# A graph network block: last group of four pairs, count blocks on VectorE, degrees first, node features read back earlier

**Profiler page.** One profiled execution on the slowest core, in us unless ns is written; L12 is line 12 of the kernel. 1 busy time (PEld: TensorE's weight loads), 2 busy tenths in 40 slices (PEclk: granted clock), 3 DMA queues, 4 the chain that ended last, 5 costly groups with the idle time before them and its releaser, 6 DMA issues.

```text
span 721.1 us, 12802 instructions
## 1 busy us (share of the span) xinstructions
PE 537.1 (74%) x4224; PEld 249.0 (35%) x4233; DVE 525.8 (73%) x1182; ACT 392.7 (54%) x714; POOL 387.5 (54%) x409
## 2 busy tenths in 40 slices
PE   4655667787787878787687887778788066689996
PEld 2312233333333333333343333333334043344443
DVE  5664589889889879889788979977788233454283
ACT  2341366766666666666666766766667065343200
POOL 8926666666666666666666666666661122125400
PEclk9555899999999999999899999999999569789999
DMA  8777789998997897897897998798776310000021
GB/s 234 237 260 211 230 234 272 266 268 238 268 257 233 269 266 217 264 262 220 267 261 228 261 249 252 221 234 274 234 221 212 123 38 1 0 1 0 2 88 56
DMA packets 58147, 142.89 MB, mean 198 GB/s; under 512 B 10238, under 2 KB 30202, under 8 KB 58070
## 3 DMA queue, kind: packets, MB, share of 16 engines
q0 software_dynamic: 25120, 102.91, 48.0%
q1 hardware_dynamic: 20838, 21.46, 9.9%
q10 hardware_dynamic: 12112, 17.57, 9.1%
HBM read 119.31 MB, written 12.39 MB: 183 GB/s over the span
## 4 chain that ended last, share of the span: by engine, by line
PE 44%; DVE 20%; issue 14%; ACT 7%; another core or an unknown queue 6%; DMA 5%; ACTq 1%; SPq 1%; DVEq 1%; POOL 0%; POOLq 0%
PE psum L1387 9%; PE psum L1285 7%; PE psum L1279 6%; PE psum L1261 6%; DVE side L1007 5%; PE psum L1250 4%; PE psum L1270 3%; DVE side L1004 3%; PE psum L1356 3%; ACT side L674 2%; DVE hot L995 2%; DMA work<-in_edge_attr 2%; ACT side L682 2%; DVE work L1007 2%
## 5 line engine op out<-in xcount | busy, mean ns | idle before, releaser
L553 POOL DMA_INDIRECT side<-node_table,src_c x234 | 235.0, 1004 | 127.2 <-remote 52.8
L674 ACT ACTIVATE side<-key_no,less_key 128x320 bf16<-128x320 f32 x314 | 159.0, 555 | 6.2 <-DVE less_key L970 2.0
L1285 PE MATMUL psum<-side,hot 128*32 128x128 f32 x1404 | 128.1, 290 | 36.4 <-issue 36.3
L682 ACT ACTIVATE side<-side,one_f 128x640 bf16<-128x640 bf16 x157 | 128.8, 820 | 14.5 <-remote 8.2
L1279 PE MATMUL psum<-side,hot 128*32 128x512 f32 x468 | 134.4, 643 | 0.8 <-DVE side L1007 0.5
L1261 PE MATMUL psum<-side 128*128 128x320 bf16 x314 | 72.9, 314 | 60.4 <-issue 52.0
L991 DVE TENSOR_TENSOR side<-node_no,slow_c 128x256 bf16<-128x256 f16 x157 | 66.3, 422 | 70.0 <-remote 66.4
L553 POOL DMA_INDIRECT work<-node_table,src_c x80 | 80.6, 1007 | 60.9 <-issue 32.4
L1007 DVE TENSOR_TENSOR side<-side,psum 128x768 f32<-128x768 f32 x117 | 110.6, 945 | 0.0
L1285 PEld LDWEIGHTS psum<-side,hot 128*32 128x32 f32 x1404 | 74.2, 114 | 68.8 <-issue 66.8
L1250 PE MATMUL psum<-w2s,radial 123*128 123x384 bf16 x314 | 82.5, 347 | 12.3 <-DMA radial<-xw 5.0
(11 more groups left out here) (192 smaller groups left out, 717.6 us busy)
## 6 DMA issues: line engine op xcount, KB each, us to landing
radial<-xw ACTq DMA_DIRECT2D x48, 180.0 KB
xw<-rc_rows SPq DMA_DIRECT2D x18, 360.0 KB
side<-node_table,src_c POOLq DMA_INDIRECT x234
sum_rows<-stage SPq DMA_DIRECT2D x212, 16.0 KB
sum_rows<-zeros_bf SPq DMA_DIRECT2D x1, 2688.0 KB, 15.6
node_table<-work ACTq DMA_DIRECT2D x8, 320.0 KB, 5.5
side<-sum_rows ACTq DMA_DIRECT2D x10, 256.0 KB, 4.9
xw<-in_x SPq DMA_DIRECT2D x1, 2304.0 KB
```

Source lines behind the costliest of these rows:

```text
L553: g.indirect_dma_start(out=rows[i % SLOT_PAIRS][:, j, :], out_offset=None, in_=node_table, in_offset=bass.IndirectOffsetOnAxis(ap=src_c[:, ...
L674: a.activation(key_off[:, b, j, :], key_no[:, :], ACT.Abs, bias=less_key[:, t:t + 1]).then_inc(L["key_off_made"], 1)
L682: a.activation(key_hot[:, b, :, :], key_off[:, b, :, :], ACT.Relu, bias=one_f[:, :], scale=-1.0).then_inc(L["key_hot_made"], 1)
L1285: last = mm(bank[b][(2 + j) * SPAN:(3 + j) * SPAN, k * C:(k + 1) * C], hot[:, i % HOTS, j, 1 + k, :], rows[s][:, j, 4 * C:5 * C], start=fi ...
```

**Timings so far.**

| what | value |
|---|---|
| median of 3 runs | 722.88 us |
| profiled execution, its own time | 722.93 us |
| its span in the profile | 721.1 us |
| busy, share of the span | PE 74%, VectorE 73%, ScalarE 54%, GpSimd 54% |
| mean granted TensorE clock | 0.901 of full speed |
| chain that ended last, by engine | PE 44%, DVE 20%, issue 14%, ACT 7%, DMA 5% |
| node features read back (2,304 and 196 KB), issued at | 549.71 and 550.18 us |
| last sum of the edge loop copied out by ScalarE, start | 558.21 us |

**Computes.**

```python
s_j = silu(s_j @ W1 + b1) @ W3 + b3
edge_basis = rbf * cutoff @ W2 + b2
s1, s2, s3 = split(s_j * edge_basis)
v_msg = v_j * s1[:, :, None] + s3[:, :, None] * edge_attr1[:, None, :]
x = x + segment_sum(concat([v_msg, s2]), dst)          # first sum, over the edges
x_j = x[src]
v = v @ U;  v_V = v @ V;  norm = norm(v_V)
h = silu(concat([norm, s]) @ Wu1 + bu1) @ Wu2 + bu2
s1, s2, s3 = split(h)
v = v * s1;  scal = dot(v, v_V) + s3
x = x + segment_sum(concat([v, scal]), dst)            # second sum, over the edges
out = layernorm(x_in + x)
```

**Patch.**

`LG` = 157 // 3 = 52 groups, of which the last has four pairs; every loop over groups runs to `LG`. The base of entry 53 in the tables is that of entry 52. All ten count blocks are turned by VectorE. The degrees of all blocks are computed ahead of the first transpose, each as soon as its count block is turned. The node features are read behind the store of the eighth group from the end, the weights of the node stage behind that of the sixth.

```diff
+    LG = PAIRS // GP
...
+        def group_of(pair):
+            return min(pair // GP, LG - 1)
+        def pairs_by(n):
+            return PAIRS if n == LG - 1 else GP * (n + 1)
...
             def store_sums(first, r_after, coef_after):
-                for n in range(NG):
+                for n in range(LG):
...
-                    if first and n == NG - 8:
+                    if first and n == LG - 8:
+                        load_x()
+                    if first and n == LG - 6:
                         load_weights()
-                    if first and n == NG - 4:
-                        load_x()
...
-            act.wait_ge(L["basis_made"], PAIRS)
-            act.wait_ge(L["counts_taken"], NG)
-            for w in range(1, NW, 2):
-                a.copy(countsT[:, 0, w, :], counts[:, w, 0:NPAD]).then_inc(S["counts_split"], 1)
+            act.wait_ge(L["counts_taken"], LG)
...
-            v.tensor_copy(base_f, lower[0][:, 0:NG]).then_inc(S["base_made"], 1)
+            v.tensor_copy(base_f[:, LG:NG], base_f[:, LG - 1:LG].to_broadcast((1, NG - LG))).then_inc(S["base_made"], 1)
...
-            for w in range(0, NW, 2):
+            for w in range(NW):
                 v.tensor_copy(countsT[:, 0, w, :], counts[:, w, 0:NPAD]).then_inc(S["counts_split"], 1)
...
             def add_up(i):
-                n, b, s = i // GP, 4 + i // GP % 2, i % SLOT_PAIRS
-                first = i % GP == 0
+                n, b, s = group_of(i), 4 + group_of(i) % 2, i % SLOT_PAIRS
+                first = i == GP * n
...
-                    if i % GP == 1 or i % GP == 0 and i == PAIRS - 1:
-                        if i >= GP:
-                            combine(i // GP - 1)
-                combine(NG - 1)
+                    if i >= GP and i == GP * group_of(i) + 1:
+                        combine(group_of(i) - 1)
+                combine(LG - 1)
...
             def degrees(w):
-                if w == 0:
-                    pe.wait_ge(S["counts_split"], NW)
+                pe.wait_ge(S["counts_split"], w + 1)
...
+            for w in range(NW):
+                degrees(w)
             turn_x1(0)
             for w in range(NW):
                 if w + 1 < NW:
                     turn_x1(w + 1)
                 vectors(w)
-                degrees(w)
```

More of the change, by code:

```diff
@@ L395, in store_sums @@
             def store_sums(first, r_after, coef_after):
-                for n in range(NG):
+                for n in range(LG):
                     into = nodes_of(n)
-                    if n == NG - 1:
+                    if n == LG - 1:
                         sp.sem_inc(S["bases_read"], 1)
@@ L427, in _ @@
                 sp.sem_inc(S["pass_seen"], 1)
-                sp.wait_ge(L["stored"], 64 * NG)
+                sp.wait_ge(L["stored"], 64 * LG)
                 sp.wait_ge(L["products_made"], 2 * PAIRS)
@@ L436, in _ @@
                 sp.wait_ge(L["summed"], PAIRS)
[L437 to L441, removed]
+                sp.wait_ge(L["shift_made"], LG)
+                sp.wait_ge(L["copied"], LG)
+                sp.wait_ge(L["combined"], LG)
+                sp.wait_ge(L["sums_taken"], LG)
+                sp.wait_ge(L["counts_taken"], LG)
                 sp.wait_ge(L["table_step"], TABLE_STEPS)
@@ L685, in take_sums @@
             def take_sums(n):
-                act.wait_ge(L["summed"], min(PAIRS, GP * (n + 1)))
+                act.wait_ge(L["summed"], pairs_by(n))
                 a.copy(total[:, :], bank[4 + n % 2]).then_inc(L["copied"], 1)
@@ L720, in key_pass @@
                 behind = (PAIRS - GP - 4) // GP + 1
-                for n in range((PAIRS - GP - 2) // GP + 1, NG):
+                for n in range((PAIRS - GP - 2) // GP + 1, LG):
                     if n - behind >= 1:
@@ L725, in key_pass @@
                     take_sums(n)
-                for n in range(behind, NG):
+                for n in range(behind, LG):
                     take_total(n)
@@ L730, in _ @@
             with more_passes(act), act.Fori(0, EXTRA) as r:
-                act.wait_ge(L["counts_taken"], NG)
-                act.wait_ge(L["combined"], NG)
+                act.wait_ge(L["counts_taken"], LG)
+                act.wait_ge(L["combined"], LG)
                 a.copy(total[:, :], zeros_bf[:, 0:1].to_broadcast((P, 4 * C))).then_inc(S["carry_zeroed"], 1)
@@ L735, in _ @@
                 key_pass(False)
-            act.wait_ge(L["stored"], 64 * NG)
+            act.wait_ge(L["stored"], 64 * LG)
             act.wait_ge(S["ld_weights"], 48)
@@ L937, in _ @@
             while far < NG:
-                then(v.tensor_tensor(lower[1][:, 0:NG], lower[0][:, 0:NG], lower[0][:, far:far + NG], ALU.min))
+                into = lower[1][:, 0:NG] if 2 * far < NG else base_f
+                then(v.tensor_tensor(into, lower[0][:, 0:NG], lower[0][:, far:far + NG], ALU.min))
                 lower.reverse()
                 far *= 2
-            v.tensor_copy(base_f, lower[0][:, 0:NG]).then_inc(S["base_made"], 1)
+            v.tensor_copy(base_f[:, LG:NG], base_f[:, LG - 1:LG].to_broadcast((1, NG - LG))).then_inc(S["base_made"], 1)
             table_vec(5)
@@ L1020, in add_counts @@
                 at = dve.snap(base_reg, min_val=0, max_val=LAST_BASE)
-                dve.wait_ge(L["counted"], min(PAIRS, GP * (n + 1)))
+                dve.wait_ge(L["counted"], pairs_by(n))
                 if n:
@@ L1047, in message_pass @@
                         piece_steps(i)
-                    if i % GP == 0:
+                    if i % GP == 0 and i // GP < LG:
                         shifts(i // GP)
@@ L1051, in message_pass @@
                         add_counts((i - 1) // GP - 1)
-                for n in range((PAIRS - 2) // GP, NG):
+                for n in range((PAIRS - 2) // GP, LG):
                     add_counts(n)
@@ L1064, in _ @@
                 dve.wait_ge(L["key_off_made"], 2 * PAIRS)
-                dve.wait_ge(L["sums_taken"], NG)
+                dve.wait_ge(L["sums_taken"], LG)
                 dve.wait_ge(L["summed"], PAIRS)
@@ L1085, in _ @@
             dve.wait_ge(L["basis_made"], PAIRS)
-            dve.wait_ge(L["counts_taken"], NG)
-            for w in range(0, NW, 2):
+            dve.wait_ge(L["counts_taken"], LG)
+            for w in range(NW):
                 v.tensor_copy(countsT[:, 0, w, :], counts[:, w, 0:NPAD]).then_inc(S["counts_split"], 1)
@@ L1254, in count @@
             def count(i):
-                n, b = i // GP, 6 + i // GP % 2
+                n, b = group_of(i), 6 + group_of(i) % 2
+                first = i == GP * n
                 pe.wait_ge(L["src_hot_made"], i + 1)
                 pe.wait_ge(L["key_hot_made"], i + 1)
-                if i % GP == 0 and n >= 2:
+                if first and n >= 2:
                     pe.wait_ge(L["counts_taken"], n - 1)
@@ L1261, in count @@
                     last = mm(bank[b][:, 0:KEYS], src_hot[:, i % 2, j, :], key_hot[:, i % 2, j, :],
-                              start=(i % GP == 0 and j == 0), stop=True, skip_group_check=True)
+                              start=(first and j == 0), stop=True, skip_group_check=True)
                 last.then_inc(L["counted"], 1)
@@ L1280, in add_up @@
                        start=first, stop=True, skip_group_check=True)
-                if i % GP == 1 or first and i == PAIRS - 1:
+                if i == GP * n + 1:
                     carry(n)
@@ L1318, in _ @@
             with more_passes(pe), pe.Fori(0, EXTRA) as r:
-                pe.wait_ge(L["counts_taken"], NG)
-                pe.wait_ge(L["sums_taken"], NG)
+                pe.wait_ge(L["counts_taken"], LG)
+                pe.wait_ge(L["sums_taken"], LG)
                 pe.wait_ge(L["products_made"], 2 * PAIRS)
```

**Effect.** Run time went down by 1.7%.

The changed kernel takes 711.63 us (median; 705.92 to 713.0), the kernel before 722.62 us beside it. The ratio is 0.9832, with a 95% interval of 0.9803 to 0.986: about 11 us, or 1.7%, faster. The profiled execution after took 713.13 us, at the upper end of these times; its span is 711.3 us, so the two traces are 9.8 us apart where the medians are 11.0.

A forecast was written before the change was run, and what follows sets the result against it. A serial chain at the hand-over from edge loop to node stage, with no engine full, was taken as the bound; 6.5 + 5.9 - 2 + 2.8 + 1 - 1, about 13 us gained, gave 709.5 us, likely 704.5 to 715.5.

The forecast's parts named there:

- Stores: End of edge loop: one store round fewer and earlier node features put ScalarE's reads 6.5 us earlier, near 563.
- The two terms with a price: Before ScalarE's first read: one store round gone, 2.93 us, and node features out of the store's queue, about 3 us.
- Count blocks: Before the first transposed copy: 5.89 us leave ScalarE; VectorE does ten instead of five, 4.2 us in idle time.
- the 1 us set aside for collisions: On VectorE at the hand-over: 1 us taken off the summed gain for collisions.
- Degrees: Before the first block: thirty matmuls, 7 to 12 us from 561.6, may hold the first transpose and take back about 2 us.
- Blocks: First four node blocks: 0.7 us leaves each as the degrees move ahead, 2.8 us.
- 1 for the clock: First node block: an already busy TensorE may run it at the higher clock, about 1 us gained.
- The way to slower: Edge loop: 2.5 MB of node features compete with gathers, 10 us; at worst about 725 us; slower by over 0.5%, chance 0.03.
- The sum, 13 us: Whole hand-over: 6.5 + 5.9 - 2 + 2.8 + 1, less 1 for collisions on VectorE, about 13 us gained.

**Why the prediction came out right in sign and size, and what it missed.**

The main cause of the 11 us is the hand-over from the edge loop to the node blocks: measured from the last copy of the loop's sums, ScalarE copies the first transposed block 9.7 us sooner (12.94 us instead of 22.61), as its five count blocks (5.7 us), a store round and the node features in front of the stores are out of its way. That the degrees moved ahead bring anything is not shown. With them alone put back between the blocks the first transposed copy came 1.2 to 2.3 us sooner, the blocks up to the fifth took 2.6 us more and the later stretch of the gates 2.4 us less, at a higher clock; that kernel took 707.65 us (702.6 to 710.4) against 711.63 (705.92 to 713.0), and the intervals overlap.

- **Stores, foretold as 6.5 us up to ScalarE's first read.** The read moved from 569.60 to 563.01 us; 5.73 us of that lie behind the last copy of sums, and 0.86 us are an edge loop that ended sooner. The two terms with a price, 2.93 us for the store round and about 3 for the features, give 5.9 us, and the longer last group takes from that: 6.5 was more than they allow, and that the read stood near 563 us was in part luck. The features are read five groups earlier by their entries (49 and 44), not six. With the node features alone read late again, the store behind them took 5.80 us and the first read came 3.2 to 3.4 us later than in the two traces of the changed kernel: the foretold 3 us, though whether the queue or the full DMA engines held that store is not separated. The kernel before needs 2.5 us more than that (10.25 us to the first read against 7.71), which goes with the store round that is gone (foretold 2.93 us); that round was not put back by itself. With the features late the kernel took 710.0 us, no more than the changed kernel, as the degrees held the first block anyway.
- **Count blocks, foretold as 5.9 us off ScalarE.** With them and the degrees put back, the first copy came 5.67 us later than with the degrees alone put back, and the kernel took 713.14 instead of 707.65 us. On VectorE the ten blocks fell into idle time, as foretold: done at 564.09 us, it then waited 2.20 us for the first read of the sums, so the 1 us set aside for collisions there did not come.
- **Degrees, foretold to hold the first transpose until 569 to 574 us and take back about 2.** It started at 570.68 us; against the kernel with the degrees between the blocks, the first copy lost 1.2 to 2.3 us.
- **Blocks, foretold as 2.8 us, 0.7 in each of the first four, and 1 for the clock.** The total of 3.6 us is near, the split is wrong. From the first block's matmuls to the second's it was 4.68 us before and 1.73 after: removed degrees and the higher clock together give 2.95 us there. The later blocks gained almost nothing: 2.52 us each before, 2.57, 2.35 and 2.35 after. With the degrees gone from TensorE, a ring of VectorE's addition and GpSimd's residual sets the pace, which the sum had not looked for: GpSimd must be done with a buffer before VectorE fills it again. The chain of waits of the changed kernel shows it, 2.35 us from one GpSimd addition to the next:

```profile
576.46 1.29 POOL xw L579
577.96 0.58 DVE side L1105
578.81 1.28 POOL xw L579
```

- **The step that failed: the clock was followed only into the first block.** The prediction counted 1 us of gain from an already busy TensorE, and nothing for the stretch of the gates, from the first norm transposes to the second messages. Between the later blocks the degree matmuls had stood in TensorE's waits for the gates, two of them here in the timeline of the kernel before, beside a wait that they shorten:

```profile
609.60 0.71 PE L1337 MATMUL psum<-radial,ones_col 128*1 128x427 bf16 x3
613.79 0.91 PE L1380 MATMUL psum<-w,side 128*128 128x384 f32 x2 [3.48 <-DVE side L1119]
...
618.04 1.08 PE L1337 MATMUL psum<-radial,ones_col 128*1 128x427 bf16 x3
```

  Moved away, they left waits of 3.7 to 4.1 us ahead of the gates' matmuls (2.7 to 3.5 us before), the granted clock of that stretch fell from 0.79 to 0.66, and the stretch grew from 41.37 to 45.70 us. The size of the loss is less sure than its sign: with the degrees between the blocks three traces of different kernels had 38.15 to 43.32 us, with the degrees ahead three had 45.70 to 45.87. With 15 matmuls of the same size added there, their result unused, the clock was 0.80 and the stretch 41.99 us; with 57 added the clock was 1.00, the stretch 34.90 us and the kernel took 700.32 us, against 711.29 us for the changed kernel on the same chip (ratios to the kernel before 0.9698, 0.9651 to 0.9745, and 0.9847, 0.9793 to 0.9901). The Trainium skill, page "TensorE: Matmul & The Clock Gate", section "HAM oscillation — how this bites in real kernels", tells of bursts of matmuls that each start at the lower clock because a wait came before them; the 2.77 us of six matmuls behind such a wait, 1.46 us with the wait filled, agree.
- **The way to slower, node features that compete with the gathers.** It did not come: while the features travelled, with the DMA engines at 1.02, the loop kept its pace, 19 VectorE instructions in 10 us, as in the kernel before.
- **The sum, 13 us.** The medians are 11.0 us apart, the two traces 9.8. In the traces the hand-over up to the first copy gave 9.67 us where 10.4 were foretold, the blocks 3.63 where 3.8 were; the loss of 4.33 us in the stretch of the gates was the missing term. That the total came so near is in part luck: the 1 us for collisions was not needed, and 0.86 us came from something that the prediction had not named either, an edge loop that ended sooner. GpSimd issues the first gather of the edge loop earlier, as the timelines of the kernel before and of the changed kernel show:

```profile
56.20 1.23 POOL L553 DMA_INDIRECT work<-node_table,src_c  x1 [16.29 <-issue]
```

```profile
52.28 1.23 POOL L562 DMA_INDIRECT work<-node_table,src_c  x1 [12.05 <-issue]
```

  In all seven traces with the change this gather stands at 52.01 to 53.06 us, and the last copy of sums at 554.65 to 558.49 instead of 559.35 us. The diff also shortens a small copy of group bases on VectorE in that stretch; whether that copy is the reason was not tried, there is one trace of the kernel before, and how much of these 0.9 to 4.7 us is in the medians stays open.

**What to carry to other kernels.**

Follow the chain through a hand-over engine by engine: a store round, a large load ahead of a store and five casts on the wrong engine were worth 2.5, 3.2 and 5.7 us here at the point that they held, and each gave this back only as far as the next engine in the chain was ready. Before taking small matmuls out of a stretch of waits, read the granted clock of that stretch: what looks like idle filler may be what keeps the clock up, and here 57 matmuls with unused results made the kernel 11 us faster than without them. When one engine is relieved, look for the ring of buffers between two others that sets the pace next.

**What the runs showed of the hardware.**

- With TensorE waiting 3.7 to 4.1 us again and again, the granted clock was 0.66 of full speed over 45.70 us, now at one of its two levels of 1.2 and 2.4 GHz and now at the other: the same six matmuls took 2.77 us in one round and 1.46 us in another. With 57 more matmuls put into the waits it stayed at 1.00, and the stretch took 34.90 us.
- Behind the end of the edge loop every engine passes a conditional block of the kernel that does not run here. VectorE stood idle for 3.48 to 5.18 us before its first cast in all eight traces, with nothing that it waited for in the profile, and TensorE's first degree matmul came 4.3 to 4.6 us behind the last copy of sums in the five traces with the degrees ahead. That passing the block is the reason was not tried.
- A store of 16 KB issued behind the 2.5 MB of node features landed after 5.20 and 5.80 us; the last store of the loop, with no such load ahead of it, took 1.39 us in the same two traces. One between them in the kernel before took 3.28 us, for which no reason is seen.
